# Issuing the first x and x2 loads from ScalarE's queue instead of SyncE's

### What does this kernel compute?

```python
N, D = 4096, 128            # x, x2: (N, D); adj: (N, N)
# block 1: two graph convolutions over the same adj, with 3 ReLU layers each
out1 = conv(adj @ layernorm(x), W1, b1);  out2 = conv(adj @ x2, W2, b2)
x = x + concat(out1, out2) @ Wm.T + bm
# block 2: FFN (128 -> 512 -> 128, GELU) on the top half of the rows by a router
x = x + ffn_of_selected(layernorm(x))
# block 3: second graph layer, weights made elementwise from adj
w = where(adj < 1, exp(-2 * (1/adj - 1)**2), 0)
x = x + w @ (layernorm(x) @ W + B)
# block 4: 8 experts, top 2, 128 -> 512 -> 128
x = x + moe(layernorm(x))
```

### What was edited?

ScalarE issues the first x2 group (into `VM`) and the first x group (into `XU`) as its first two instructions, x2 first; its function table is loaded behind them. SyncE's list loses these two, so that the two halves of tile 0 are next to each other in it. What is loaded, the semaphores, the layout in DRAM and all other work are the same.

```diff
@@ SyncE
                     if n < HALVED:
                         sp.dma_start(raw[n][:, 0:CW], place["tile", n][:, 0:CW]).then_inc(half_in[n], 16)
-                        if n == 0:
-                            load_x(0)
-                            load_x2(0)
                         sp.dma_start(raw[n][:, CW:], place["tile", n][:, CW:]).then_inc(adj_in[n], 16)
@@ ScalarE
         @block.scalar
         def _(act):
+            a, b = XG[0]
+            act.dma_start(VM[:, a:b, :], place["x2", 0].rearrange("p (t d) -> p t d", d=D)).then_inc(x2_in_s[0], 16)
+            act.dma_start(XU[:, a:b, :], place["x", 0].rearrange("p (t d) -> p t d", d=D)).then_inc(x_in_s[0], 16)
             act.preload_act_table_set("natural_log_exp_and_others")
```

### Where does the old version spend its time?

The page is one execution under the profiler, slowest core; times in us unless marked ns, Lnnn a source line. Parts: engine busy times, 40 slices in busy tenths (PEclk is TensorE's granted clock), DMA queues, the critical chain, the costliest instruction groups (busy, mean ns, idle before and its releaser), DMA issues.

```text
span 550.0 us, 7207 instructions; the slowest of 8 cores (549.3 to 550.0 us)
## 1 busy us (share of the span) xinstructions
PE 545.2 (99%) x2578; PEld 441.2 (80%) x2578; DVE 375.9 (68%) x764; ACT 341.8 (62%) x511; POOL 101.0 (18%) x102
## 2 busy tenths in 40 slices
PE   9999999999999999999999999999999999999998
PEld 5888888878888888888888888888765665889997
DVE  5876777768787879869677685665649878634112
ACT  4677876866776766657765773464236766726642
POOL 2322387110221006020100000000203341300000
PEclk9999999999999999999999999999999999999999
DMA  7999989799599989995996977552069900900000
GB/s 233 308 318 282 339 268 291 203 324 318 149 285 298 234 217 241 302 273 153 329 302 215 261 214 195 178 179 77 1 165 312 294 32 1 294 13 1 1 2 20
DMA packets 34148, 111.67 MB, mean 203 GB/s; under 512 B 3648, under 2 KB 4928, under 8 KB 33984
## 3 DMA queue, kind: packets, MB, share of 16 engines
q1 hardware_dynamic: 34112, 111.21, 67.9%
HBM read 98.35 MB, written 12.85 MB: 202 GB/s over the span
## 4 chain that ended last, share of the span: by engine, by line
PE 91%; DVE 5%; DMA 2%; ACT 1%; issue 0%; DVEq 0%; ACTq 0%
PE bank L1279 23%; PE bank L1281 23%; PE bank L1280 23%; PE bank L1534 5%; PE bank L1477 5%; PE bank L1380 4%; PE bank L1347 3%; DMA raw<-stream_dram 2%; DVE alo L864 1%; PE bank L1394 1%; PE bank L1337 1%; ACT ahi L600 1%; PE bank L1389 1%; PE bank L1357 0%; DVE sens L901 0%
## 5 line engine op out<-in xcount | busy, mean ns | idle before, releaser
L864 DVE TENSOR_TENSOR alo<-raw,ahi 128x1024 fp32r<-128x1024 f32 x126 | 163.7, 1303 | 91.3 <-ACT ahi L600 91.0
L600 ACT ACTIVATE ahi<-raw 128x1024 fp32r<-128x1024 f32 x126 | 133.0, 1057 | 114.6 <-PE bank L1281 101.8
L1279 PE MATMUL bank<-ahi,xhi 128*128 128x512 f32 x508 | 200.2, 394 | 0.0
L1281 PE MATMUL bank<-ahi,xlo 128*128 128x512 f32 x508 | 198.1, 390 | 0.0
L1280 PE MATMUL bank<-alo,xhi 128*128 128x512 f32 x508 | 197.7, 389 | 0.0
L1279 PEld LDWEIGHTS bank<-ahi,xhi 128*128 128x128 f32 x508 | 95.4, 188 | 20.7 <-issue 0.7
L1280 PEld LDWEIGHTS bank<-alo,xhi 128*128 128x128 f32 x508 | 95.4, 188 | 20.4 <-issue 0.7
L1281 PEld LDWEIGHTS bank<-ahi,xlo 128*128 128x128 f32 x508 | 95.3, 188 | 20.4
L506 POOL TENSOR_SCALAR rs_v<-mv 128x4 f32<-128x4 f32 x7 | 4.2, 607 | 215.1 <-DVE mv L923 215.1
L1534 PEld LDWEIGHTS bank<-w,hfull 128*128 128x128 f32 x256 | 29.8, 192 | 0.5
L1534 PE MATMUL bank<-w,hfull 128*128 128x128 f32 x256 | 30.2, 275 | 0.0
(11 more groups left out here) (218 smaller groups left out, 701.4 us busy)
## 6 DMA issues: line engine op xcount, KB each, us to landing
raw<-stream_dram SPq DMA_DIRECT2D x126, 512.0 KB, 7.2
sens<-stream_dram SPq DMA_DIRECT2D x16, 512.0 KB, 8.0
sens_dram<-sens SPq DMA_DIRECT2D x16, 512.0 KB, 8.2
wt<-sens_dram SPq DMA_DIRECT2D x8, 1024.0 KB, 12.1
stage<-moe_w_dram SPq DMA_DIRECT2D x8, 256.0 KB, 8.6
parts_dram<-phi SPq DMA_DIRECT2D x8, 256.0 KB, 7.0
parts_dram<-plo SPq DMA_DIRECT2D x8, 256.0 KB, 7.7
w1hi<-parts_dram SPq DMA_DIRECT2D x4, 512.0 KB, 21.3
```

The source lines that it names most:

```text
L600: act.activation(ahi[n % R1][:, :], raw[n % A1][:, :], ACT.Copy).then_inc(hi_ready, 1)
L864: dve.tensor_tensor(alo[n % R1][:, :], raw[n % A1][:, :], ahi[n % R1][:, :].bitcast(f32), ALU.subtract).then_inc(lo_ready, 1)
L1279: pe.matmul(dst, whi, mhi, start=start, stop=False)
L1281: return pe.matmul(dst, wlo, mhi, start=False, stop=stop)
```

### How fast was the old version?

| | |
|---|---|
| time, median of 3 | 552.12 us (551.75 to 552.25) |
| the profiled execution: its time / its span | 551.7 us / 550.0 us |
| spans of the 8 cores | 549.3 to 550.0 us |
| granted TensorE clock, every core | 1.000 |
| PE busy | 545.2 us (99% of the span) |
| DVE / ACT / POOL busy | 68% / 62% / 18% |
| DMA, share of the 16 engines | 68%, 203 GB/s mean |
| chain that ended last | PE 91%, DVE 5%, DMA 2%, ACT 1% |

### What was predicted before the run?

TensorE, busy without a gap from 30 to 60 us, was taken as the bound; of -0.37 us at most, about 0.2 us was counted: 552.12 - 0.2 = 551.9 us, range 551.2 to 552.6 us.

### What happened to the run time?

Change in run time: +0.36%.

The changed kernel is slower: 554.45 us against 552.06 us for the kernel before on the same chip, a ratio of 1.0036 with a 95% interval of 1.0026 to 1.0046, which is 2.0 us. (Of 12 executions of each kernel one was in a state in which the cores of a die are clocked down; it is left out of the ratio.) The profiled execution took 553.02 us.

What follows compares the result with a forecast made beforehand.

Steps and rivals of the forecast that it cites:

- TensorE does not wait for x or x2: At the start, 17 warm-up matmuls keep TensorE busy from 1.11 to 7.77 us, so the first real matmul keeps its place.
- An earlier x2 only lengthens that slack: ScalarE finishes rounding x2 about 1.2 us before the warm-up ends; an earlier x2 was claimed to gain nothing there.
- The gain: TensorE's wait at 15.95 us for VectorE's low part of tile 3: -0.37 us at most, about 0.2 us counted.
- The table load: ScalarE's table load, behind two load issues: some 0.9 us of delay, in time that it spends waiting for tile 0.
- The way to the slower side: x some 2 us later against 0.59 us slack of its low part: 1.4 us reach the end, 553.5 us; chance 0.06.

### Why was the prediction wrong?

The main cause is that the first half of tile 0, x and x2 no longer have the transfer engines to themselves at the start. On one queue they were the first 512 KB to be moved. With x2 and x on ScalarE's queue and the tiles following at once on SyncE's, all are moved side by side, and the three loads that TensorE's first products hang on finish later: on the slowest core the tile's half was rounded at 6.65 us instead of 4.94 us and x reached VectorE at 7.85 us instead of 5.79 us, and TensorE stood still for 0.85 and 1.12 us. Its first six real products were through 1.84 us later than before on that core, whose span grew by 2.0 us. With x alone put back on SyncE's queue, behind the tile's first half, the loss in time was gone (ratio 1.0005, 0.9991 to 1.0019, against 1.0036). With SyncE's later tiles held back to 2.9 us, two queues still in use, x reached VectorE at 4.65 to 6.38 us on all cores, against 5.61 to 7.85 us with the change. So the tiles moving beside them are at least a part of what made x late. The time did not come back (ratio 1.0022, 1.0012 to 1.0032), since the held second half of tile 0 was then late itself, at 9.14 us on the slowest core. Which share of the lateness of x is due to the earlier tiles and which to the second queue alone isn't settled: with all of tile 0, x2 and x in this order on one queue x was late too (6.4 to 7.3 us), and yet the ratio was only 1.0008 (0.9998 to 1.0018).

Rows that show the sharing, to 5 us, on core 6 and then on its neighbour 7 (packets and MB, then by queue: q1 is SyncE's, q10 ScalarE's):

```profile
DMA packets 298, 0.45 MB, mean 90 GB/s; under 512 B 16, under 2 KB 139, under 8 KB 298
...
q1 hardware_dynamic: 167, 0.33, 29.9%
q10 hardware_dynamic: 131, 0.13, 17.6%
```

```profile
DMA packets 622, 0.89 MB, mean 178 GB/s; under 512 B 62, under 2 KB 314, under 8 KB 622
...
q1 hardware_dynamic: 340, 0.63, 38.1%
q10 hardware_dynamic: 282, 0.26, 21.7%
```

The packets of the two queues are near each other (167 and 131, 340 and 282), the bytes are 2.5 to 1, since a row of x is 1 KB and a half row of a tile 2 KB. So x, last of 256 KB on its queue, is complete when far more has moved in all: on core 7 its statistics start at 5.61 us, after 0.89 MB in the first 5 us, while before the change they started at 4.28 us, after 0.41 MB in 4 us. The Trainium skill, DMA: Bandwidth & Descriptors, section "Queues, rings and completion order", says that each transfer engine takes turns between the queues that have work, a packet at a time, and that SyncE's and ScalarE's queues run on the same 16 engines. The near-equal packet counts of the two queues agree with that rule.

Point by point:

- The prediction took it that TensorE does not wait for x or x2 before the change, since the warm-up ends at 7.77 us. That was read rightly on core 7, one of the four with a quick start, and does not hold on all cores. On core 2, before the change, the warm-up ended at 6.97 us and the weight loads of TensorE were already held by VectorE's low part of tile 0 and by the low part of x2:

```profile
6.33 0.66 DVE L868 TENSOR_TENSOR alo<-raw,ahi 128x512 fp32r<-128x512 f32 x1
...
7.04 0.19 PEld L1294 LDWEIGHTS bank<-alo,xhi 128*128 128x128 f32 x1 [0.26 <-DVE alo L868]
...
7.64 0.19 PEld L1297 LDWEIGHTS bank<-ahi,xlo 128*128 128x128 f32 x1 [0.41 <-POOL xlo L464]
```

- The step "An earlier x2 only lengthens that slack" failed: an earlier issue was taken for an earlier arrival, and for one that costs the others nothing. x2, asked for at 0.79 us instead of 1.71 us, did land earlier on core 7 with its quick start (4.4 us against 6.1 us), but later on core 6 (6.8 us against 6.3 us). The first half of tile 0 came later on all eight cores, by 0.05 to 2.6 us, and x on seven, by 1.2 to 3.6 us, though both were asked for as early as before.
- The gain was put at 0.37 us at most, for a wait for tile 3 at 15.95 us, and was not to be had in full: 0.37 us is the idle time of the weight loads. The matmuls themselves, overlapped with them, started 0.33 us apart there (15.62 and 15.95 us) instead of the usual 0.23 us, so 0.1 us was lost. On the slowest cores it was swamped by 1.1 to 2.0 us of new waits. Of the four cores with the quick start one ended earlier (core 1, 549.4 us against 549.9 us), one the same (core 3, 549.3 us) and two later (550.4 and 550.2 us against 549.7 and 550.0 us).
- The table load behind ScalarE's two issues cost nothing, as said: it ended at 3.0 us, and on the slowest core ScalarE then still waited 3.65 us for the tile.
- The way to the slower side was named ("x lands later, behind x2 on the new queue and beside the tiles") and priced at 1.4 us, by a delay of 2 us and a slack of 0.59 us, and it got a chance of 0.06. x did come about that much later, by 2.06 us on core 6, and the executions without a drop of the clock lost 1.0 us (553.09 against 552.06 us). But the wait was not the one that was priced. The 0.59 us were the slack of x's low part, read on core 7. TensorE stood still earlier, for x2 and for the low part of tile 0, which VectorE makes behind the statistics of x. That part had no slack on core 2 before the change (rows above) and 0.27 us on core 4, where it was ready at 7.31 us and taken at 7.58 us. That the priced 1.4 us lie near the measured loss is in part luck, and the chance given to it was far too low.
- The clock was left out altogether, a term put at nothing without a reason, and by the measured times it is the other half of the loss: 7 of 11 executions had a core at a mean of 0.997 and averaged 554.60 us, 1.5 us above the other four (553.09 us). 7/11 of 1.5 us is 1.0 us, and with the 1.0 us of the other four it makes the 2.0 us that were measured; that is a split of the measured times and shows no cause. What a mean of 0.997 is was seen where such a core was profiled: with 24 warm-up matmuls, with all early loads on one queue, and with the later tiles held back, the granted clock of the slowest core fell to 0.50 for some 3 us between 10.5 and 15.5 us, behind long waits of TensorE (1.04 us; 0.30 and 1.54 us; 0.53 and 1.51 us). Not every such wait brings it: a core with 0.85 and 1.12 us, in the changed kernel, and one with 2.01 us, with x issued ahead of x2, kept their clock. With the second wait filled by 5 useless matmuls none of 9 executions had such a core, but on another chip and without the changed kernel beside it. That the waits bring the drop is likely, then, but not shown beyond doubt, and what decides between a drop and none is open. The Trainium skill, TensorE: Matmul & The Clock Gate, section "HAM oscillation — how this bites in real kernels", tells of a matmul kernel whose TensorE is clocked down again after waits for transfers; the drops seen here, behind such waits, agree.

### What carries over to other kernels?

In these runs the loads on one queue arrived in about the order in which they were asked for: with tile 0 ahead of x2 and x, its first half was rounded by 4.60 us on every core and x came last. A second queue on the same engines gives that order up: with x2 and x on it the half was rounded at up to 6.65 us. So what the first products need should stay ahead of everything else, on one queue, or have the other queue held, at the price of what is held. Read slack on all cores and take the least, not that of the core that the page shows. And idle time of TensorE early in the kernel can cost more than itself: here the executions lost 1.0 us without a drop of the clock and 2.0 us on average.

### What was not expected of the hardware?

- Neighbouring cores start unequally: one of each two moved 0.48 to 0.59 MB in its first 5 us and the other 0.67 to 0.75 MB, and with two queues in use 0.42 to 0.49 and 0.83 to 0.91 MB. With one queue and the whole of tile 0 first both moved 0.68 to 0.76 MB. The core that is slow changes from execution to execution (cores 0, 2, 5 and 6 in one profile, 1, 3, 4 and 7 in another). The Trainium skill, HBM Reference, section "Specifications (TRN2)", says that the two cores of a pair share the bandwidth of their memory; the sums of two neighbours in 5 us (1.17 to 1.31, 1.25 to 1.38 and 1.40 to 1.48 MB in these three kernels) vary less than their shares, which fits that. That this sharing makes the split, and why it is so uneven, isn't shown by any run here.
- Executions with a core whose clock fell took about 1.5 us more, and it fell only in some executions of the same kernel: none of the cores of the profiled execution of the changed kernel fell, with 1.97 us of waits on core 6, while with 24 warm-up matmuls a core with one long wait of 1.04 us did.
